# A second layer normalisation carried as one factor per token through a graph layer's first stages

## The chip, the cores and the metric

The kernel runs on one core of one Trainium2 chip. The metric is the device time of one execution in microseconds (us), as the median of several runs. A core has five engines that run side by side and meet at semaphores: TensorE (PE, matrix products and transposes), VectorE (DVE), ScalarE (ACT), GpSimd (POOL) and SyncE (SP, which here only issues DMA transfers). 16 DMA engines move data between memory and the core.

## The reference

A layer over 1250 nodes with 512 features, 41250 sorted edges, a linear-attention mix and a mixture of 32 experts. What matters here is that two branches start from the same normalised rows, and that the mix normalises them once more:

```python
xn = _layernorm(x, axis=-1)                      # (x - mean) / sqrt(var + 1e-5)
x = x + _L0_gnn_ref(xn, edge_index, ...) + _L0_mix_ref(xn[None], ...)[0]
x = x + _L0_ffn_ref(_layernorm(x, axis=-1)[None], ...)[0]

def _L0_mix_ref(x, norm_gamma, w_qkv, w_out, out_gamma):
    x = layer_norm(x, norm_gamma)                # (x - mu) * rsqrt(var + 1e-5) * gamma
    qkv = jnp.einsum('bnc,fc->bnf', x, w_qkv)
    q, k, v = jnp.split(qkv, 3, axis=-1)         # then into 8 heads of 64
    q = jax.nn.softmax(q, axis=-1) * scale       # over the 64 features of a head
    k = jax.nn.softmax(k, axis=-2)               # over the 1250 tokens
    context = jnp.einsum('bhnd,bhne->bhde', k, v)
    out = jnp.einsum('bhde,bhnd->bhne', context, q)
    out = jnp.einsum('bnf,cf->bnc', out.transpose(...).reshape(...), w_out)
    return layer_norm(out, out_gamma)
```

Rows of xn already have mean 0 and variance v/(v + 1e-5), where v is the variance of the row of x. The second normalisation is therefore the factor 1/sqrt(v/(v + 1e-5) + 1e-5) for the token, times gamma for the feature.

## The kernel before

The tokens are 10 tiles of 125 rows (`xrow`, TOK = 125, NT = 10), features are four chunks of 128 (DC = 4). The program is a row of stages, each a block in which every engine has its own list of instructions; at the end of a block the engines meet, and nothing of the next block, its DMA issues included, starts before. The stages are: `stage_norm`; `stage_mix`, in three blocks; counting the edges (`stage_count`); then folding of weights, graph attention, a tail and the experts. Products keep float32 accuracy by splitting an operand into a high and a low part (`hi` in fp32r, `lo` the rest) and adding three products (`PARTS`: hi·hi, hi·lo, lo·hi).

`stage_norm` loads x in five DMAs of two tiles each (line 283, SP's queue) and the edge lists (`g_raw`, line 177, ACT's queue). DVE turns the edge lists into codes (`make_codes`, lines 190 to 196), takes the statistics of each tile (`bn_stats`, lines 305 and 117), works out for each of 20 windows which blocks of edges it spans (`make_spans`, lines 218 to 239), copies the turned codes (lines 245, 246), forms the inverse root (`inverse_root`, lines 127 to 131) and normalises the tiles in place (line 311). Then twelve units follow, one for a chunk of features and a group of up to four tiles: PE transposes into one of four PSUM banks (line 340), ACT copies the high part out (line 328), DVE subtracts for the low part (line 317), and only then is the bank free again. The result is `xnT`, which the graph branch uses later.

The first block of `stage_mix` begins with its own loads (gamma, line 1784; the three 1 MB parts of `w_qkv`, line 1788; `w_out`, line 1790). DVE does statistics, inverse root and normalisation of all ten tiles again (lines 117 to 131 and 1799). Then 24 units of the same kind follow: twelve of the weights q, k, v (lines 1835, 1822, 1808; `wt`), twelve of x with gamma as factor (lines 1840, 1822, 1810; `xm_t`).

The second block is the keys and values: for four chunks of 128 features PE forms the keys for all tokens (`keys`, line 1983), ACT copies them out of PSUM (line 1884), DVE takes the maximum over the tokens (line 1925), ACT takes the exponential (line 1888), PE turns the result back (line 1991) and DVE copies it (`turn`, line 1932). Between them PE forms the values tile by tile (line 2006). The third block goes through the ten tiles: queries, their softmax, products, store.

## Time and profile before

| | |
|---|---|
| median of 3 runs | 1961.59 us (1961.11 to 1962.71) |
| the profiled execution, its own time | 1954.07 us |
| its span in the profile | 1952.2 us |
| PE busy | 1670.6 us (86%) |
| DVE busy | 1069.7 us (55%) |
| ACT busy | 485.2 us (25%) |
| mean granted clock of PE | 0.933 |

The span runs from the first to the last instruction in the profile; times of rows are counted from its start. A row of the timeline gives start, length, engine, line, operation, output<-input, count, and in brackets how long the engine stood idle before and for whom it waited. Equal instructions that follow each other are merged into one row; they overlap a little, so length over count is their pitch, and a single one's mean duration is a little longer. PE is pipelined, and a busy PE isn't a PE at its peak. "PEld" is its weight load, "SPq" a DMA issue. The granted clock is 1.0 at 2.4 GHz and 0.5 at 1.2 GHz.

### The profile page before, as it was taken

How to read it: one execution, taken by the hardware profiler on the slowest of the kernel's cores; microseconds unless marked ns; L12 is line 12 of the kernel's file. 1: busy time of each engine (PE TensorE's matmuls, PEld its weight loads, DVE VectorE, ACT ScalarE, POOL GpSimd, SP SyncE). 2: the span in 40 equal slices, each digit the busy share in tenths (PEclk: the TensorE clock that was granted, in tenths of full speed). 3: DMA queues.
4: the chain of work that ended last, by engine and by line, in shares of the span. 5: the costliest groups of instructions: out<-in, count | busy, mean ns of one | idle time of the engine just before them, and what ended most of it. 6: DMA issues, size and time to landing. Idle time of an engine off the chain costs nothing. (4 is left out here: it accounts for less than half of the span.)

```text
span 1952.2 us, 25758 instructions
## 1 busy us (share of the span) xinstructions
PE 1670.6 (86%) x8998; PEld 1359.8 (70%) x8998; DVE 1069.7 (55%) x2348; ACT 485.2 (25%) x828; POOL 191.5 (10%) x177
## 2 busy tenths in 40 slices
PE   2889557888999979999999999999998754888886
PEld 2677323335888769988899889888987644767664
DVE  7425689996554245545545545455576653443442
ACT  1422100003333021212212212122233322433432
POOL 0000340000000034410000000000001121111111
PEclk9899869997999989999999999999999976988998
DMA  2100350002552133312011111110112254888885
GB/s 102 44 1 22 129 168 22 17 18 90 182 185 100 60 107 99 103 58 85 23 45 51 56 48 46 42 47 23 66 42 66 56 184 152 260 257 257 268 260 155
DMA packets 98892, 194.92 MB, mean 100 GB/s; under 512 B 8512, under 2 KB 11328, under 8 KB 98768
## 3 DMA queue, kind: packets, MB, share of 16 engines
q1 hardware_dynamic: 74305, 147.72, 22.5%
q0 software_dynamic: 11136, 19.79, 4.5%
q10 hardware_dynamic: 13391, 26.64, 4.0%
q8 instruction: 34, 0.56, 0.1%
q14 instruction: 26, 0.21, 0.0%
HBM read 146.38 MB, written 50.28 MB: 101 GB/s over the span
## 5 line engine op out<-in xcount | busy, mean ns | idle before, releaser
L461 PE MATMUL c_acc<-c_src_hot,c_dst_hot 125*128 125x313 bf16 x852 | 151.9, 317 | 67.9 <-DVE c_src_hot L431 63.4
L461 PEld LDWEIGHTS c_acc<-c_src_hot,c_dst_hot 125*128 125x128 bf16 x852 | 64.7, 107 | 155.2 <-DVE c_src_hot L431 137.4
L431 DVE TENSOR_SCALAR c_src_hot<-g_side_no,g_col 125x625 bf16<-125x625 f16 x426 | 165.9, 447 | 0.1
L2363 DVE TENSOR_TENSOR e_down_lo<-e_weights,e_down_hi 128x512 fp32r<-128x512 f32 x128 | 79.9, 686 | 108.9 <-ACT e_down_hi L2315 108.9
L1447 ACT ACTIVATE a_score<-a_score,a_shift 125x1254 f32<-125x1254 f32 x40 | 53.8, 1345 | 303.7 <-DVE a_shift L1538 303.7
L2422 PEld LDWEIGHTS e_mid_bank<-e_rows_t,e_weights 128*128 128x128 f32 x1024 | 122.1, 196 | 8.6 <-ACT e_rows_t L2302 4.8
L2422 PE MATMUL e_mid_bank<-e_rows_t,e_weights 128*128 128x98 f32 x1024 | 121.2, 278 | 4.5 <-ACT e_rows_t L2302 4.5
L1642 PE MATMUL a_bank_c<-xnT_hi,a_query_w_hi 128*128 (+1 forms) x320 | 93.9, 293 | 8.6 <-DVE a_query_w_lo L1504 8.6
L1642 PE MATMUL a_bank_c<-xnT_lo,a_query_w_hi 128*128 (+1 forms) x320 | 91.9, 287 | 0.0
L1642 PE MATMUL a_bank_c<-xnT_hi,a_query_w_lo 128*128 (+1 forms) x320 | 91.7, 286 | 0.0
L1683 PE MATMUL a_bank_b<-a_value_hi,a_prob_t_hi 125*125 125x512 f32 x200 | 81.4, 407 | 0.0
L1683 PE MATMUL a_bank_a<-a_value_hi,a_prob_t_hi 125*125 125x512 f32 x200 | 81.2, 406 | 0.0
L1683 PE MATMUL a_bank_b<-a_value_lo,a_prob_t_hi 125*125 125x512 f32 x200 | 80.6, 403 | 0.0
L1683 PE MATMUL a_bank_b<-a_value_hi,a_prob_t_lo 125*125 125x512 f32 x200 | 80.0, 400 | 0.0
L1683 PE MATMUL a_bank_a<-a_value_hi,a_prob_t_lo 125*125 125x512 f32 x200 | 79.6, 398 | 0.0
L1683 PE MATMUL a_bank_a<-a_value_lo,a_prob_t_hi 125*125 125x512 f32 x200 | 79.6, 398 | 0.0
L2293 POOL DMA_INDIRECT acc_dram<-e_out,e_rows x32 | 52.3, 1633 | 265.2 <-DMA acc_dram<-e_out,e_rows 152.7
L1543 DVE SCALAR_TENSOR_TENSOR a_score<-a_count,a_score 125x1254 f32<-125x1254 uint16 x40 | 59.6, 1491 | 20.8 <-ACT a_score L1447 20.7
L1642 PEld LDWEIGHTS a_bank_c<-xnT_hi,a_query_w_hi 128*128 128x128 f32 x320 | 63.6, 199 | 9.0 <-DVE a_query_w_lo L1504 9.0
L2315 ACT ACTIVATE e_down_hi<-e_weights 128x512 fp32r<-128x512 f32 x128 | 69.7, 618 | 0.0
L429 DVE TENSOR_TENSOR c_dst_hot<-c_dst_no,g_code 125x384 bf16<-125x384 f16 x142 | 59.6, 419 | 16.6 <-PE c_acc L461 9.5
L1560 DVE SCALAR_TENSOR_TENSOR a_hold<-a_bank_b,a_inv_den,a_hold 125x512 f32<-125x512 f32 x18 | 13.5, 751 | 99.4 <-PE a_bank_b L1683 99.4
(397 smaller groups left out, 3901.0 us busy)
## 6 DMA issues: line engine op xcount, KB each, us to landing
e_weights<-in_L_ffn_W SPq DMA_DIRECT2D x64, 1024.0 KB, 8.7
a_count<-counts_dram SPq DMA_DIRECT2D x40, 305.2 KB
a_hold<-hidden_dram ACTq DMA_DIRECT2D x18, 500.0 KB
hidden_dram<-a_hold ACTq DMA_DIRECT2D x15, 500.0 KB
slots_in_dram<-c_zero_rows SPq DMA_DIRECT2D x1, 6296.5 KB
e_rows<-slots_in_dram SPq DMA_DIRECT2D x32, 196.8 KB
f_query_raw<-in_L_gnn_Wq SPq DMA_DIRECT2D x4, 1024.0 KB, 5.1
f_key_raw<-in_L_gnn_Wk SPq DMA_DIRECT2D x4, 1024.0 KB, 7.3
```

The lines of the kernel that those rows point to most:

```text
L429: dve.tensor_tensor(dst_hot[:, ring, :, :], dst_no[:, w, :, :], codes, ALU.is_equal)
L431: dve.tensor_scalar(src_hot[:, ring, k, :], edges.side_no[:, :], edges.col[:, bass.ds(r * SUB + k, 1)], None, ALU.is_equal).then_inc(hot_r ...
L461: ins = pe.matmul(acc[w % 2][:, i, 0:cols.stop - cols.start], dst_hot[:, ring, :, k], src_hot[:, ring, k, cols], start=opens and k == 0, s ...
L1447: act.activation(score[t][:, :], score[t][:, :], ACT.Exp, bias=shift[:, t:t + 1], scale=SCALE).then_inc(exp_done, 1)
L1543: dve.scalar_tensor_tensor(score[t][:, :], count[t][:, :], 1.0, score[t][:, :], ALU.mult, ALU.mult, accum_out=den[:, t:t + 1]).then_inc(we ...
L1560: dve.scalar_tensor_tensor(held[:, t, :], bank[0:TOK, 0, :], inv_den[:, t:t + 1], held[:, t, :], ALU.mult, ALU.add).then_inc(added, 1)
L1642: ins = pe.matmul(half(bank_c, m), query_w[x][:, c, P * m:P * (m + 1)], xnT[y][:, c, bass.ds(g * GRP, GRP)], start=(c == 0 and n == 0), st ...
L1683: ins = pe.matmul(pair[t][0:TOK, 0, :], prob_t[x][:, s, TOK * t:TOK * (t + 1)], value[y][:, s, :], start=(s == 0 and n == 0), stop=(s == N ...
L2293: pool.indirect_dma_start(out=acc_rows[:, :], out_offset=bass.IndirectOffsetOnAxis(ap=rows[e % RING][:, D + 1:ROW].bitcast(U32), axis=0), ...
L2315: act.activation(down_t[k % 2][0][:, c, :], down[k][:, c, :], ACT.Copy).then_inc(down_hi, 1)
L2363: ins = dve.tensor_tensor(down_t[k % 2][1][:, c, :], down[k][:, c, :], down_t[k % 2][0][:, c, :].bitcast(F32), ALU.subtract)
L2422: ins = pe.matmul(mid_bank[k % 2][:, CAP * h:CAP * (h + 1)], up[k][:, c, P * h:P * (h + 1)], rows_t[k % 2][:, c, :], start=(c == 0), stop= ...
```

## The change

`stage_norm` and the first block of `stage_mix` become one block. A new class `MixInputs` holds the weights and issues their loads; they are queued on SP behind x. The second statistics, the second inverse root over the rows and the second normalisation are gone: from the variance and the inverse root at hand DVE forms `again_in` = v·rstd² + 1e-5 for all tokens at once, ACT its root, and `inverse_root` the factor `scale` (125 x 10). The products of the mix now take `xnT` (the graph branch's transposed rows) instead of `xm_t`, and gamma goes into the weights as they are split. The factor per token is applied to the products: for the keys along the row of tokens by DVE as it copies them out of PSUM (`scale_row`, the factor spread over 128 partitions by ten small products on PE), for the values as the scale of ACT's copy, for the queries as the scale of ACT's exponential. Twelve units of x instead of 24, twelve of weights as before and three for `scale_row` make 27. x is loaded in ten DMAs (120 and 5 rows of each pair of tiles); the first four tiles are normalised as soon as they are there; `make_spans` moves into the block of keys and values, ahead of the first `top`.

```diff
--- before.py
+++ after.py
...
+    def copy_codes(self, dve):
+        dve.wait_ge(self.reach_spread, 1)
+        dve.tensor_copy(self.reach_row[:, :], self.reach_bank[0:NW, 0:2 * NEB]).then_inc(self.reach_copied, 1)
...
+class MixInputs:
+
+    FEAT = MIX_HEADS * MIX_DIM
+    Q, K, V = 0, 1, 2
...
+        self.wt = [[b.sb(f"m_wt_{i}_{k}", [P, DC, self.FEAT], F32R) for k in ("hi", "lo")] for i in "qkv"]
+        self.shared = b.sb("m_shared", [P, NT * D])
+        self.raw = [self.shared[:, 2048 * i:2048 * (i + 1)].rearrange("p (c n) -> p c n", c=DC) for i in range(2)]
+        self.w_out_raw = b.sb("m_w_out_raw", [P, DC, self.FEAT])
+        self.scale = b.sb("m_scale", [TOK, NT])
+        self.scale_row = b.sb("m_scale_row", [P, N])
...
+    EARLY, REST = slice(0, 4), slice(4, NT)
...
+        units = ([("x", 0, c) for c in range(DC)] + [("w", inputs.K, c) for c in range(DC)]
+                 + [("x", g, c) for g in (1, 2) for c in range(DC)]
+                 + [("w", w, c) for w in (inputs.V, inputs.Q) for c in range(DC)] + [("s", g, 0) for g in range(3)])
...
             for g in range(NG):
-                sp.dma_start(xrow[:, 2 * g:2 * g + 2, :], view[:, 2 * g:2 * g + 2, :]).then_inc(x_loaded[g], 16)
-            edges.move_spans(sp)
-            sp.wait_ge(edges.span_loaded, 16)
+                for rows in (slice(0, SPLIT), slice(SPLIT, TOK)):
+                    sp.dma_start(xrow[rows, 2 * g:2 * g + 2, :], view[rows, 2 * g:2 * g + 2, :]).then_inc(x_loaded[g], 16)
+            inputs.load(sp, inputs.K, 0)
+            inputs.load(sp, inputs.V, 1)
+            sp.wait_ge(turned, 2 * DC)
+            inputs.load(sp, inputs.Q, 0)
+            inputs.load_out(sp)
...
+            tile_stats(EARLY)
+            normalize(EARLY, 0)
             edges.make_codes(dve)
-            for t in range(4):
-                if t % 2 == 0:
-                    dve.wait_ge(x_loaded[t // 2], 16)
-                dve.bn_stats(stats[:, t, :], xrow[:, t, :])
-            edges.make_spans(dve)
-            node_stats(dve, link, xrow, stats, mean_var, root_in, x_loaded, 4).then_inc(var_ready, 1)
-            dve.wait_ge(root_ready, 1)
-            inverse_root(dve, link, root_in[:, :], root[:, :], scratch[:, :], rstd[:, :])
-            for t in range(NT):
-                dve.tensor_scalar(xrow[:, t, :], xrow[:, t, :], mean_var[:, t, 0:1], rstd[:, t:t + 1],
-                                  ALU.subtract, ALU.mult).then_inc(row_ready, 1)
-            for u, (g, c) in enumerate(units):
-                n = TOK * len(tile_parts(g))
-                cols = slice(500 * g, 500 * g + n)
-                dve.wait_ge(hi_ready, u + 1)
-                dve.tensor_tensor(xnT_lo[:, c, cols], bank[u % 4][:, 0:n], xnT_hi[:, c, cols].bitcast(F32),
-                                  ALU.subtract).then_inc(lo_ready, 1)
+            low(0, DC)
+            tile_stats(REST)
+            edges.copy_codes(dve)
+            normalize(REST, 1)
+
+            link(dve.tensor_tensor(again_in[:, :], mean_var[:, :, 1], rstd[:, :], ALU.mult))
+            link(dve.tensor_tensor(again_in[:, :], again_in[:, :], rstd[:, :], ALU.mult))
+            link(dve.tensor_scalar(again_in[:, :], again_in[:, :], EPS, None, ALU.add))
+            dve.sem_inc(again_ready, 1)
+            low(DC, 2 * DC)
+            dve.wait_ge(again_root_ready, 1)
+            inverse_root(dve, link, again_in[:, :], again_root[:, :], scratch[:, :], inputs.scale[:, :])
+            dve.sem_inc(scale_ready, 1)
+            low(2 * DC, 6 * DC)
...
+            high(0, DC)
+            act.wait_ge(var_ready, 2)
+            act.activation(root[:, REST], root_in[:, REST], ACT.Sqrt).then_inc(root_ready, 1)
+            act.wait_ge(gamma_ready, 1)
+            high(DC, 2 * DC)
+            act.wait_ge(again_ready, 1)
+            act.activation(again_root[:, :], again_in[:, :], ACT.Sqrt).then_inc(again_root_ready, 1)
+            high(2 * DC, len(units))
...
+                        pe.wait_ge(scale_ready, 1)
+                        for j, t in enumerate(tile_parts(i)):
+                            ins = pe.matmul(bank[u % 4][:, TOK * j:TOK * (j + 1)],
+                                            inputs.scale[:, t:t + 1].to_broadcast([TOK, P]), ident[0:TOK, 0:TOK],
+                                            start=True, stop=True)
...
+            turn(0, DC)
             edges.turn(pe, ident)
-            for u, (g, c) in enumerate(units):
-                if u >= 4:
-                    pe.wait_ge(lo_ready, u - 3)
-                pe.wait_ge(row_ready, tile_parts(g)[-1] + 1)
-                for i, t in enumerate(tile_parts(g)):
-                    ins = pe.transpose(bank[u % 4][:, TOK * i:TOK * (i + 1)], xrow[:, t, P * c:P * (c + 1)],
-                                       ident[0:TOK, 0:TOK])
-                ins.then_inc(turned, 1)
+            turn(DC, len(units))
...
-def stage_mix(nc, xrow, ident, w_qkv, w_out, norm_gamma, mixed, mixed_norm):
-
-
-    FEAT = MIX_HEADS * MIX_DIM
-    with ExitStack() as outer:
-        b = Buffers(nc, outer)
-        xm_t = [b.sb(f"m_xm_t_{k}", [P, DC, N], F32R) for k in ("hi", "lo")]
...
-            units = [("w", i, c) for i in range(3) for c in range(DC)] + [("x", g, c) for g in range(3) for c in range(DC)]
...
+                if u < TURNS:
+                    act.activation(value[:, u, :], src[0:TOK, :], ACT.Copy, scale=scale[:, u:u + 1]).then_inc(row_hi, 1)
...
+            key_part(0)
...
+            def top(f):
+                dve.wait_ge(key_done, f + 1)
+                for part, cols in wide(key_bank[f % 2], slice(0, P)):
+                    out, by = key_exp[f % 2][:, cols], scale_row[:, cols]
+                    if cols.start == 0:
+                        out, by = out.rearrange("p (b n) -> p b n", n=500), by.rearrange("p (b n) -> p b n", n=500)
+                    ins = dve.tensor_tensor(out, part, by, ALU.mult)
+                ins.then_inc(key_copied, 1)
+                dve.wait_ge(key_copied, f + 1)
+                dve.tensor_reduce(key_top[:, f:f + 1], key_exp[f % 2][:, :], AX.X, ALU.max,
+                                  negate=True).then_inc(top_ready, 1)
...
+            edges.make_spans(dve)
+            top(0)
...
-                def key_part(f):
-                    act.wait_ge(key_done, f + 1)
-                    for part, cols in wide(key_bank[f % 2], slice(0, P)):
-                        out = key_exp[f % 2][:, cols]
-                        ins = act.activation(out.rearrange("p (b n) -> p b n", n=500) if cols.start == 0 else out,
-                                             part, ACT.Copy)
-                    ins.then_inc(key_copied, 1)
-                    act.wait_ge(top_ready, f + 1)
...
+                act.activation(query[t % 2][:, :], query[t % 2][:, :], ACT.Exp, scale=scale[:, t:t + 1]).then_inc(exp_done, 1)
```

The order of DVE's instructions in the first stage before, from the copies of the edge codes on (`n_` names belong to `stage_norm`, `m_` names to the mix), the rows ahead of these being codes, four statistics and spans:

```order
L117 BN_STATS n_stats<-xrow 125x6 x6
L120 BN_AGGR n_mean_var<-n_stats 125x2 x10
L122 TENSOR_SCALAR n_root_in<-n_mean_var 125x10
L127 RECIPROCAL n_rstd<-n_root 125x10
...
L311 TENSOR_SCALAR xrow<-xrow,n_mean_var,n_rstd 125x512 x10
L317 TENSOR_TENSOR xnT_lo<-n_bank,xnT_hi 128x500 x8
L317 TENSOR_TENSOR xnT_lo<-n_bank,xnT_hi 128x250 x4
```

All ten tiles went through the statistics before the first was normalised. DVE's order in the merged stage, from its first normalisation to its end (line numbers of the changed kernel):

```order
L370 TENSOR_SCALAR xrow<-xrow,n_mean_var,n_rstd 125x512 x4
L181 CAST g_row<-g_raw 110x750
...
L379 TENSOR_TENSOR xnT_lo<-n_bank,xnT_hi 128x500 x4
L359 BN_STATS n_stats<-xrow 125x6 x6
...
L370 TENSOR_SCALAR xrow<-xrow,n_mean_var,n_rstd 125x512 x6
L396 TENSOR_TENSOR n_again_in<-n_mean_var,n_rstd 125x10
...
L381 SCALAR_TENSOR_TENSOR m_wt_k_lo<-n_bank,n_gamma,m_wt_k_hi 128x512 x4
L114 RECIPROCAL m_scale<-n_again_root 125x10
...
L379 TENSOR_TENSOR xnT_lo<-n_bank,xnT_hi 128x500 x4
L379 TENSOR_TENSOR xnT_lo<-n_bank,xnT_hi 128x250 x4
L381 SCALAR_TENSOR_TENSOR m_wt_v_lo<-n_bank,n_gamma,m_wt_v_hi 128x512 x4
L381 SCALAR_TENSOR_TENSOR m_wt_q_lo<-n_bank,n_gamma,m_wt_q_hi 128x512 x4
```

The codes and the units of the first four tiles now stand between the two parts of the statistics, and the weights' units stand among those of x. In the block of keys and values the head of DVE's list is now this (before, it began with two TENSOR_REDUCE of line 1925, then the COPY of line 1932):

```order
L221 TENSOR_SCALAR g_over<-g_reach_row,g_window 20x110
...
L242 CAST g_span_int<-g_span 20x2
L1936 TENSOR_TENSOR m_key_exp<-m_key_bank,m_scale_row 128x1000
L1936 TENSOR_TENSOR m_key_exp<-m_key_bank,m_scale_row 128x250
L1939 TENSOR_REDUCE m_key_top<-m_key_exp 128x1
```

The spans, 18 instructions, stand ahead of the first keys, and each maximum has two multiplications in front of it that ACT's two copies of line 1884 were before.

## Rows read from the trace of the kernel before

**Rows 1.** Busy time by stage: us (instructions) per engine, granted clock, DMA share, GB/s.

```profile
0.00:39.20 39.20, 9.83 (x50) 7.43 (x50) 25.91 (x74) 7.58 (x14) 1.69 (x11) 1.00 0.21 74
39.20:68.30 29.10, 16.18 (x89) 12.60 (x89) 26.96 (x61) 13.55 (x25) 0.00 (x1) 0.69 0.41 145
68.30:156.80 88.50, 78.19 (x412) 65.36 (x412) 19.38 (x30) 24.64 (x43) 0.98 (x2) 0.97 0.00 1
```

**Rows 2.** Timeline of DVE in the first stage.

```profile
7.61 0.55 DVE L190 CAST g_row<-g_raw 110x750 f32<-110x750 int32 x1 [7.61 <-DMA g_raw<-in_dst]
...
9.95 0.54 DVE L196 SCALAR_TENSOR_TENSOR g_code_row<-g_row,g_upper 110x375 f32<-110x375 f32 x1
...
12.63 1.29 DVE L305 BATCH_NORM_STATS2 n_stats<-xrow 125x6 f32<-125x512 f32 x2 [0.94 <-DMA xrow<-in_x]
13.83 0.30 DVE L218 TENSOR_SCALAR g_over<-g_reach_bank,g_window 20x110 f32<-20x110 f32 x1
...
18.22 0.48 DVE L246 TENSOR_SCALAR g_code<-g_turn 125x330 f16<-125x330 f32 x1
...
24.70 1.29 DVE L117 BATCH_NORM_STATS2 n_stats<-xrow 125x6 f32<-125x512 f32 x2 [2.67 <-DMA xrow<-in_x]
26.02 0.78 DVE L120 BATCH_NORM_AGGREGATE n_mean_var<-n_stats 125x2 f32<-125x6 f32 x10
...
27.29 0.22 DVE L127 RECIPROCAL n_rstd<-n_root 125x10 f32<-125x10 f32 x1 [0.28 <-ACT n_root L324]
...
28.36 4.65 DVE L311 TENSOR_SCALAR xrow<-xrow,n_mean_var,n_rstd 125x512 f32<-125x512 f32 x10
...
32.93 6.12 DVE L317 TENSOR_TENSOR xnT_lo<-n_bank,xnT_hi 128x500 fp32r<-128x500 f32 x12
```

**Rows 3.** Timeline of the second stage, all engines, and the first instruction after it.

```profile
39.35 0.27 SPq L1784 DMA_DIRECT2D m_gamma_in<-in_L_mix_norm_gamma  x1
39.38 6.03 DVE L117 BATCH_NORM_STATS2 m_stats<-xrow 125x6 f32<-125x512 f32 x10 [0.33 <-PEq L257]
...
40.66 0.26 PE L1828 MATMUL m_gamma_bank<-ident,m_gamma_in 4*128 4x4 f32 x1 [2.47 <-DMA m_gamma_in<-in_L_mix_norm_gamma]
...
53.25 2.49 DVE L1808 TENSOR_TENSOR m_wt_q_lo<-m_bank,m_wt_q_hi 128x512 fp32r<-128x512 f32 x4 [0.74 <-ACT m_wt_q_hi L1822]
...
68.31 0.92 PEld L1983 LDWEIGHTS m_key_bank<-m_xm_t_hi,m_wt_k_hi 128*128 128x128 f32 x3 [1.58 <-issue]
```

**Rows 4.** SP queue's packets, MB, share of 16 engines: 5 to 20, then 51 to 53 us.

```profile
q1 hardware_dynamic: 919, 1.82, 31.5%
```

```profile
q1 hardware_dynamic: 376, 0.77, 99.9%
```

**Rows 5.** Windows at the start, columns as in the first group.

```profile
0.00:1.75 1.75, 0.00 (x0) 0.00 (x0) 0.00 (x0) 0.00 (x0) 0.90 (x10) 1.00 0.00 0
10.00:20.00 10.00, 1.76 (x8) 1.34 (x6) 8.47 (x28) 0.00 (x0) 0.00 (x0) 1.00 0.33 126
```

**Rows 6.** Groups of DVE by shape: busy us, mean ns of one, idle before.

```profile
L1810 DVE SCALAR_TENSOR_TENSOR m_xm_t_lo<-m_bank,m_gamma,m_xm_t_hi 128x500 fp32r<-128x500 f32 x8 | 5.3, 728 | 0.0
L317 DVE TENSOR_TENSOR xnT_lo<-n_bank,xnT_hi 128x500 fp32r<-128x500 f32 x8 | 4.8, 668 | 0.0
```

**Rows 7.** Timeline of PE's weight loads for transposes in the second stage.

```profile
45.03 3.28 PEld L1835 LDWEIGHTS m_bank<-ident,m_shared 128*128 128x128 f32 x16 [4.20 <-DMA m_shared<-in_L_mix_w_qkv]
...
59.57 0.41 PEld L1840 LDWEIGHTS m_bank<-ident,xrow 125*128 125x128 f32 x4 [0.18 <-DVE m_wt_v_lo L1808]
```

**Rows 8.** Timeline around the third chunk of keys: copy, maximum, next keys.

```profile
109.02 1.27 ACT L1884 ACTIVATE m_key_exp<-m_key_bank 128x1000 f32<-128x1000 f32 x2 [9.28 <-PE m_key_bank L1983]
110.33 1.46 DVE L1925 TENSOR_REDUCE m_key_top<-m_key_exp 128x1 f32<-128x1250 f32 x1 [8.53 <-ACT m_key_exp L1884]
...
113.30 0.83 PE L1983 MATMUL m_key_bank<-m_xm_t_hi,m_wt_k_hi 128*128 128x500 f32 x3 [3.23 <-DVE m_shared L1932]
```

**Rows 9.** Window at the start of the keys, columns as in the first group.

```profile
67.80:74.60 6.80, 6.26 (x19) 5.32 (x20) 0.22 (x1) 0.00 (x0) 0.98 (x2) 0.52 0.00 1
```

More of the change, by code:

```diff
@@ L165, in open @@
         self.reach_spread = tmp.sem("g_reach_spread")
+        self.reach_copied = tmp.sem("g_reach_copied")
         self.span_ready = tmp.sem("g_span_ready")
@@ new lines, in normalize, with low @@
+            def normalize(tiles, part):
+                dve.wait_ge(root_ready, part + 1)
+                inverse_root(dve, link, root_in[:, tiles], root[:, tiles], scratch[:, tiles], rstd[:, tiles])
+                for t in range(tiles.start, tiles.stop):
+                    dve.tensor_scalar(xrow[:, t, :], xrow[:, t, :], mean_var[:, t, 0:1], rstd[:, t:t + 1],
+                                      ALU.subtract, ALU.mult).then_inc(row_ready, 1)
+            def low(first, last):
+                for u in range(first, last):
+                    kind, i, c = units[u]
+                    (hi, lo), n = place(kind, i, c)
+                    dve.wait_ge(hi_ready, u + 1)
+                    if kind == "x":
+                        ins = dve.tensor_tensor(lo, bank[u % 4][:, 0:n], hi.bitcast(F32), ALU.subtract)
+                    else:
+                        ins = dve.scalar_tensor_tensor(lo, bank[u % 4][:, 0:n], gamma[:, c:c + 1], hi.bitcast(F32),
+                                                       ALU.mult, ALU.subtract)
+                    ins.then_inc(lo_ready, 1)
@@ L324, in _, with high @@
-            act.activation(root[:, :], root_in[:, :], ACT.Sqrt).then_inc(root_ready, 1)
-            for u, (g, c) in enumerate(units):
-                n = TOK * len(tile_parts(g))
-                act.wait_ge(turned, u + 1)
-                act.activation(xnT_hi[:, c, 500 * g:500 * g + n], bank[u % 4][:, 0:n],
-                               ACT.Copy).then_inc(hi_ready, 1)
+            def high(first, last):
+                for u in range(first, last):
+                    kind, i, c = units[u]
+                    parts, n = place(kind, i, c)
+                    act.wait_ge(turned, u + 1)
+                    act.activation(parts[0], bank[u % 4][:, 0:n], ACT.Copy,
+                                   scale=gamma[:, c:c + 1] if kind == "w" else 1.0).then_inc(hi_ready, 1)
```

824 lines of the change are left out of this document (395 added, 429 removed).

## The prediction

> **What bounds the kernel now.** I first read the busy time by stage, because the stages are separated by barriers and a stage's worth can only be read inside it. In the table [rows 1] the reader is to see that the first two stages, up to 68.3 us where the first keys start [rows 3], are DVE's: it is busy 25.91 of 39.2 us and then 26.96 of 29.1, while PE and ACT stay at about half or below. The stage of keys and values is the other way round: PE 78.19 of 88.5 us, DVE 19.38, ACT 24.64. The page's 86% for PE over the whole span therefore says nothing about the place of the change.
>
> Then I read DVE's timeline in the first stage [rows 2], for what its 13 us without work are. It sits idle until the edge lists land at 7.61, then waits for tiles of x; the second pair of tiles is there at 12.63, the fifth at 24.70. From 24.70 on nothing but DVE's own work ends any wait for long: statistics, aggregation, a root, normalisation, twelve units. In the second stage [rows 3] DVE repeats statistics and normalisation on all ten tiles, and the weights, whose loads are issued only after the barrier, are split behind that. So the two stages are one chain: x lands, DVE works, barrier, DVE works again. Nothing behind them overlaps it, since each later block waits at its barrier; what is saved before the first keys is saved in the end.
>
> **How long the merged stage takes.** I count from T, the landing of the second pair of tiles, with the old pitches in the new order, since DVE is never far from busy after that.
>
> T first. On the SP queue the 125-row loads kept 31.5% of 16 DMA engines busy, which is 5.0 engines, and the 128-row loads 99.9%, all 16 [rows 4]. The former moved 126 GB/s [rows 5], 25 for each engine. 125 is 5 x 25 and 128 is 16 x 8, so I read the number of engines as a divisor of the rows, and 120 = 15 x 8 rows as 15 engines, some 375 GB/s. Ahead of the second pair's end lie two pairs of 125x2x512 floats (1.02 MB) and both edge lists of 110x375 words (0.33 MB): 1.35 MB, 3.6 us. No byte moves before 1.75 [rows 5], and a small load needed 1.3 us from issue to use (39.35 to 40.66, [rows 3]): 6.7. Ten issues instead of five stand on SP's queue, so I take T = 7.0. The bounds are 6.7 and the old 12.63.
>
> The Trainium skill, page "DMA: Bandwidth & Descriptors", section "Why a DMA increments its semaphore by 16 and not by 1", says that a transfer uses the largest number of engines up to 16 that divides the rows: 5 for 125 and 15 for 120. The trace agrees for 125 (31.5% of 16) and 128 (99.9%); no run here shows 120 yet.
>
> From T on DVE does, in its new order [rows 2, 3]:
> - two tiles' statistics 1.29, aggregation of four tiles 0.31 (0.78 for ten), from there to the first normalised tile 1.56 (26.80 to 28.36: addition, ACT's root, inverse root), four tiles 4 x 0.465 = 1.86: 5.0;
> - the codes, 7.61 to 10.49: 2.9;
> - all twelve low parts of x: 6.1;
> - six tiles' statistics 6 x 0.603 = 3.6, aggregation 0.5, addition 0.2, three copies of at most 0.48 that also cover ACT's root 1.3, inverse root 1.07 (27.29 to 28.36), six tiles 2.8: 9.5;
> - three linked 125x10 steps for the factor at a fifth of an inverse root each, 0.6, and its inverse root 1.07: 1.7;
> - twelve low parts of weights. The old pitch is 2.49/4 = 0.62; with gamma they become the two-operation form, which on 128x500 costs 728 instead of 668 ns [rows 6]: 12 x 0.68 = 8.2.
>
> Sum 33.4. Behind DVE's last low part ACT still has to finish the three copies of the factor's row. Two copies of 1250 columns took 1.27 [rows 8], three perhaps 1.6, of which 0.7 lie beside DVE's last unit: 0.9. The barrier costs 0.3 [rows 3]. PE's four transposes of a unit need 0.82 at the half clock and 0.41 at the full one [rows 7], against DVE's 0.68 or less: if PE stayed at half for the last 16 units, DVE would wait about 2.0 in all, if not, nothing; I take 1.0. The first keys then start at 7.0 + 33.4 + 0.9 + 0.3 + 1.0 = 42.6 instead of 68.3: **25.7 us earlier**.
>
> What I cost at nothing there: the second pair of statistics and normalisations are simply gone (10.7 us of DVE, [rows 2, 3]: 6.03 and the 4.65 of an equal pass). Also free are the loads of w_qkv and w_out, now queued behind x: 2 MB at some 380 GB/s end near 17 us, and DVE first needs a key weight 20 us after T; without that cover they would cost the second stage's old wait of 4.2 us [rows 7].
>
> **The stage of keys and values.** The spans (13.83 to the last copy at 18.22, some 4.4 us [rows 2]) stand in front of the first maximum. They run while PE forms the first keys, 36 products, of which the first 19 took 6.26 us [rows 9]; nobody waits. Their small DMA moves with them and is used one stage later. If keys were ready at once, this would cost 4.4. The multiplication from PSUM replaces ACT's copy: 1.27 for 1250 columns there, and on DVE 2.5 times the pitch of 0.58 for 500 columns, 1.5. It matters once, where the fourth keys wait 3.23 us for the bank that DVE frees behind the third maximum [rows 8]: +0.2. Elsewhere DVE has 69 us to spare. ACT loses 5 us of copies, but it isn't the bound, so no gain; bounds 0 and 4 x 0.3. The scale on the values' copies and the queries' exponentials lengthens ACT, which is three quarters idle: 0 to 0.1 each at the fill of the third block, +0.2 together. The page "VectorE: DVE Perf Modes" of the Trainium skill (Specifications) speaks against moving this copy: VectorE sits closer to SBUF, ScalarE to PSUM. It gives no price, and the trace has 1.27 against my 1.5.
>
> **Sum.** -25.7 + 0.4 = -25.3 us. The profiled execution took 1954.07 us, so 1928.8; the median of the runs shown is 7.5 us higher, 1961.59, so I forecast **1936.3 us**.
>
> **Rivals.**
> - *x comes no faster* (chance 0.12). For it: no row shows a 120-row load, and twice as many issues share the queue. Then T = 12.63; the six late tiles are first asked for at T + 10.2 = 22.9, their last pair at 25.3, when it has landed (24.70), so nothing more is lost. 5.6 us less gain: 1941.9.
> - *The keys start at the full clock* (0.17). Now PE runs its first keys at half speed: 0.52 granted over 6.8 us [rows 9], worth 3.1. The old stage ended on units of two transposes, the new one ends on eight units of four, which ran at full speed at 59.6 [rows 7]. Against it: the factor's ten small products and the barrier leave PE idle just before. Gives 1933.2.
> - *Slower: the clock stays at half through the keys and values* (0.02). PE's work there at the full clock, 78.2 - 6.3 = 72 us [rows 1, 9], would double: 2008. It turns the sign once more than 25.3 us of it runs at half speed. Against it: before, the half clock held for these 6.8 us alone (0.97 granted over the whole stage, [rows 1]), and the products are the same.
> - *Nothing changes* (0.01): a wait that I don't see, 25 us long, would have to take the place of DVE's passes; nothing in the first 68 us is as long as that except x.
>
> **How the numbers follow.** The forecast itself has 0.68: T between 6.7 and 8, PE's waits 0 to 2.0, the half clock at the keys a few us longer or shorter by where it falls, together 1933.5 to 1940. Reaching to the fuller clock below and most of the slow x above, 8 in 10 lie in 1930 to 1943. About 0.2% (4 us) is what a measurement here tells from no change; every case but two is far beyond it: faster 0.97, same 0.01, slower 0.02.
>
> **What would show it.** In the changed kernel's profile: SP's queue at about 15 of 16 engines while x loads and the second pair's statistics starting near 7 (wrong if near 12.6); the merged stage's DVE without a wait over 1 us after that; the first key weights loaded at 41 to 44; a granted clock near 0.5 for the first 6 us of keys; the wait of the fourth keys at 3.2 to 3.8; the stage of keys and values 88 to 89 us long, and the third block as long as before. The forecast is wrong if the units behind the factor wait on one another at more than 0.85 each, or if a stage behind the mix doesn't move up with the rest.

## The result and the profile after

The changed kernel took 1932.61 us (median of 4 runs, 1930.51 to 1933.54); the kernel before, on the same chip, 1962.15 us (4 runs, 1961.11 to 1965.34). The ratio is 0.9845, 95% interval 0.9828 to 0.9862: 29.5 us less. The forecast was 1936.3 us. The profiled execution took 1932.7 us, its span is 1931.0 us.

The windows of the changed kernel, by stage, and the first 6.8 us of its keys; the columns are those of [rows 1]:

```profile
0.00:45.90 45.90, 21.49 (x119) 18.38 (x120) 33.51 (x84) 16.99 (x32) 1.73 (x12) 0.85 0.55 155
45.90:52.70 6.80, 6.80 (x35) 5.90 (x36) 3.56 (x18) 1.25 (x1) 1.08 (x2) 1.00 0.00 0
45.90:133.30 87.40, 76.73 (x413) 64.28 (x413) 29.04 (x56) 20.41 (x35) 1.08 (x2) 0.98 0.00 1
```

One stage of 45.9 us stands where two took 68.3 [rows 1]; DVE works 33.5 us in it instead of 52.9. The first keys now run at a granted clock of 1.00, 35 products in 6.8 us, where it was 0.52 and 19 products [rows 9].

The merged stage in the timeline, DVE and the ends on ACT and PE, answering to [rows 2] and [rows 3]:

```profile
5.59 1.29 DVE L359 BATCH_NORM_STATS2 n_stats<-xrow 125x6 f32<-125x512 f32 x2 [2.85 <-DMA xrow<-in_x]
9.61 1.29 DVE L359 BATCH_NORM_STATS2 n_stats<-xrow 125x6 f32<-125x512 f32 x2 [2.73 <-DMA xrow<-in_x]
...
17.43 2.43 DVE L379 TENSOR_TENSOR xnT_lo<-n_bank,xnT_hi 128x500 fp32r<-128x500 f32 x4
19.77 3.65 DVE L359 BATCH_NORM_STATS2 n_stats<-xrow 125x6 f32<-125x512 f32 x6
...
30.11 2.73 DVE L381 SCALAR_TENSOR_TENSOR m_wt_k_lo<-n_bank,n_gamma,m_wt_k_hi 128x512 fp32r<-128x512 f32 x4 [0.59 <-DVE n_again_in L398]
...
38.71 3.23 DVE L381 SCALAR_TENSOR_TENSOR m_wt_v_lo<-n_bank,n_gamma,m_wt_v_hi 128x512 fp32r<-128x512 f32 x4 [0.74 <-ACT m_wt_v_hi L416]
41.85 2.72 DVE L381 SCALAR_TENSOR_TENSOR m_wt_q_lo<-n_bank,n_gamma,m_wt_q_hi 128x512 fp32r<-128x512 f32 x4
...
45.90 0.81 PE L1998 MATMUL m_key_bank<-xnT_hi,m_wt_k_hi 128*128 128x500 f32 x3 [0.75 <-PEq L283]
```

T, the second pair of tiles, is at 9.61. After it no bracket holds a wait above 0.74: the six late tiles at 19.77 find x there, and no weight is late. The chain ends on DVE at 44.57 (41.85 + 2.72).

A second profile of the changed kernel (after_again, below) has T later and its first keys nevertheless at 45.56. The lines are its T, then a window over the units of values and queries, first of the profile above, then of after_again; the granted clock is the third number from the end:

```profile
10.34 1.28 DVE L359 BATCH_NORM_STATS2 n_stats<-xrow 125x6 f32<-125x512 f32 x2 [3.21 <-DMA xrow<-in_x]
```

```profile
36.00:43.00 7.00, 6.89 (x39) 5.92 (x40) 5.87 (x11) 5.70 (x11) 0.00 (x0) 0.70 0.00 0
```

```profile
36.00:43.00 7.00, 6.43 (x44) 4.66 (x45) 6.56 (x13) 6.21 (x12) 0.00 (x0) 1.00 0.01 2
```

From T to the first keys it takes 36.3 us above and 35.2 there. In the former PE's transposes of the value weights ran in part at the half clock, and DVE waited for them.

DMA in the changed kernel while x loads. First the queues between 2 and 10 us (packets, MB, share of 16 engines), then two windows, of x with the edge lists and of weights behind it, whose last two columns are DMA share and GB/s:

```profile
q1 hardware_dynamic: 758, 1.46, 78.1%
q10 hardware_dynamic: 242, 0.33, 18.4%
```

```profile
6.00:8.00 2.00, 0.00 (x0) 0.00 (x0) 0.88 (x2) 0.00 (x0) 0.00 (x0) 1.00 1.03 228
...
18.00:20.00 2.00, 2.00 (x11) 1.31 (x10) 2.00 (x5) 0.75 (x2) 0.00 (x0) 1.00 0.98 374
```

With the edge lists' queue all 16 engines are busy, against 5 of 16 before [rows 4], but they move 228 GB/s where the 128-row weights move 374 at the same share.

The third chunk of keys of the changed kernel, as in [rows 8]:

```profile
83.73 1.52 DVE L1936 TENSOR_TENSOR m_key_exp<-m_key_bank,m_scale_row 128x1000 f32<-128x1000 f32 x2 [7.26 <-PE m_key_bank L1998]
85.29 1.46 DVE L1939 TENSOR_REDUCE m_key_top<-m_key_exp 128x1 f32<-128x1250 f32 x1
...
88.26 1.41 PE L1998 MATMUL m_key_bank<-xnT_hi,m_wt_k_hi 128*128 128x500 f32 x3 [3.48 <-DVE m_shared L1946]
```

The multiplication takes 1.52 and the fourth keys wait 3.48. Their first three products then take 1.41, where three at the full clock take some 0.74: this execution has a stretch at the half clock here.

### The profile page after: what moved, and what is told of

Its sections match the earlier page's. It is cut to its first block and busy times, and to the rows that moved or that the text cites. A ratio compares the mean times of both kernels' runs of the same rounds, so it can differ in the third digit from the quotient of the medians.

```text
span 1931.0 us, 25668 instructions
## 1 busy us (share of the span) xinstructions
PE 1664.2 (86%) x8978; PEld 1356.3 (70%) x8978; DVE 1060.1 (55%) x2323; ACT 477.2 (25%) x812; POOL 189.7 (10%) x177
## 5 line engine op out<-in xcount | busy, mean ns | idle before, releaser
L2310 POOL DMA_INDIRECT acc_dram<-e_out,e_rows x32 | 52.6, 1643 | 267.0 <-DMA acc_dram<-e_out,e_rows 186.8
L1679 DVE SCALAR_TENSOR_TENSOR a_hold<-a_bank_b,a_inv_den,a_hold 125x512 f32<-125x512 f32 x18 | 13.5, 751 | 99.4 <-PE a_bank_b L1802 99.4
```

Of the source, the lines that this page charges most:

```text
L2310: pool.indirect_dma_start(out=acc_rows[:, :], out_offset=bass.IndirectOffsetOnAxis(ap=rows[e % RING][:, D + 1:ROW].bitcast(U32), axis=0), ...
```

## The experiments

The table has all kernels by landmarks of their traces: the first product of the keys, the length of the keys' stage (to the first query) with its granted clock, and the first product of the experts' `e_mid_bank` with the time from there to the last one. "Single" is one run. Each ratio is to the kernel before, run beside it, whose median was 1964.9 for before_again, after_again, x_125_rows and x_two_queues, 1958.8 for before_split, factor_alone, x_last and x_128_rows, 1957.8 for early_loads, spans_first and edges_behind, and 1962.2 for weights_pieces. Between these groups only the ratios can be compared, not the microseconds.

| kernel | us | ratio, 95% | keys | stage, clock | experts, length |
|---|---|---|---|---|---|
| before | 1962.15 | | 68.3 | 88.6, 0.97 | 1639.0, 287.7 |
| before_again | 1964.19 | 0.9984 to 1.0017 | 68.8 | 89.0, 0.96 | 1642.7, 292.7 |
| after | 1932.61 | 0.9828 to 0.9862 | 45.9 | 87.4, 0.98 | 1615.2, 290.4 |
| after_again | 1936.64 | 0.9843 to 0.9891 | 45.6 | 85.9, 1.00 | 1613.9, 295.6 |
| before_split | 1959.44 | 0.9978 to 1.0022 | 64.6 | 91.8, 0.93 | 1640.8, 289.2 |
| factor_alone | 1951.53 | 0.9948 to 0.9974 | 59.3 | 88.9, 0.96 | 1631.6, 290.1 |
| early_loads | 1945.4 single | | 52.6 | 89.2, 0.96 | 1625.9, 292.0 |
| spans_first | 1930.01 single | | 48.6 | 86.0, 1.00 | 1617.5, 285.0 |
| x_last | 1939.7 | 0.9846 to 0.9918 | 45.3 | 91.6, 0.93 | 1621.6, 293.1 |
| x_125_rows | 1947.82 | 0.9892 to 0.9944 | 52.6 | 87.5, 0.98 | 1622.0, 299.8 |
| x_two_queues | 1941.4 | 0.9854 to 0.9902 | 45.4 | 87.5, 0.98 | 1616.2, 299.4 |
| x_128_rows | 1932.12 | 0.9814 to 0.988 | 43.4 | 86.0, 1.00 | 1612.7, 294.2 |
| edges_behind | 1929.56 | 0.9834 to 0.9874 | 43.8 | 87.4, 0.98 | 1613.9, 288.9 |
| weights_pieces | 1931.44 single | | 42.8 | 86.0, 1.00 | 1611.4, 293.1 |

**Both kernels once more**, unchanged, since the two profiles differ by 21.2 us and the medians by 29.5.

> The kernel before, unchanged, profiled once more. The two profiles shown differ by 21.2 us, the medians by 29.5, so 8 us are not in the pair of traces. Theory A: the stages up to the experts repeat to within 0.5 us (first keys at 68.3, first up-product of the experts at 1639.0) and the experts' stage alone differs from execution to execution, by up to some 8 us; this profile's span then lies between 1950 and 1964 and the whole difference to 1952.2 stands behind the first up-product. Theory B: the earlier stages vary by as much; the first up-product then moves by more than 2 us. Ratio 1.00.

> The changed kernel, unchanged. First keys at 45.9 and first up-product of the experts at 1615.2 within 0.5 us by theory A, anything behind by up to 8 us. By the traces the change is worth 23.8 us up to the experts, so if the rest is chance the ratio tends to 0.988 over many runs; if the median difference of 29.5 is the change's own, to 0.985.

The groups of the experts' up-product, first for the kernel before, then for its second profile: count, durations, first and last start.

```profile
L2422 PE MATMUL e_mid_bank<-e_rows_t,e_weights x1024: 245/275/532, 1639.0 to 1926.7; 128*128 128x98 f32 x171
```

```profile
L2422 PE MATMUL e_mid_bank<-e_rows_t,e_weights x1024: 245/275/531, 1642.7 to 1935.4; 128*128 128x98 f32 x171
```

The spans are 8.4 us apart, of which 5.0 lie between these two times and 3.7 before them. The first keys repeat to 0.4 us (68.3 and 68.8, 45.9 and 45.6), as theory A has it, but the experts' start doesn't: it moved by 3.7 and by 1.3 us, which was the sign of theory B. So the stages between vary too, and the experts' stage most: over all 14 profiles it took 285.0 to 299.8 us, long and short ones with each kind of kernel. A profile's end is therefore no measure of an edit in the first 70 us, and the experts' start is one to some 4 us only; the first keys are the good landmark. By the experts' start the change is worth 23.8 us (1639.0 to 1615.2) in the first pair of profiles and 28.8 in the second. By the first keys, that is in the first two stages, it is worth 22.4 and 23.2. What the second pair has beyond that lies in the stage of keys and values (89.0 to 85.9 us, at 0.96 and 1.00 of the clock) and in the third block (77.6 to 75.8).

**The pieces of x.** First the old 125-row loads in the changed kernel, with the key weights cut into 120 and 8 rows instead, to see whether the rate goes with x or with the number of rows.

```diff
-                for rows in (slice(0, SPLIT), slice(SPLIT, TOK)):
-                    sp.dma_start(xrow[rows, 2 * g:2 * g + 2, :], view[rows, 2 * g:2 * g + 2, :]).then_inc(x_loaded[g], 16)
-            inputs.load(sp, inputs.K, 0)
+                sp.dma_start(xrow[:, 2 * g:2 * g + 2, :], view[:, 2 * g:2 * g + 2, :]).then_inc(x_loaded[g], 16)
+            for rows in (slice(0, SPLIT), slice(SPLIT, P)):
+                sp.dma_start(inputs.raw[0][rows, :, :], rows_of[rows, :, :]).then_inc(inputs.raw_loaded[0], 16)
```

> The changed kernel with the old loads of x (125 rows, five DMAs), and the key weights in pieces of 120 and 8 rows behind it. Of the loads: the second pair of tiles lands at 12.6 instead of 9.6, first keys at 48.9 instead of 45.9, 3.0 us slower. Why 120-row pieces moved only some 230 GB/s with all engines busy: theory 1, the 120-row shape itself (engines writing to the same part of the on-chip memory at a time), then the key weights in 120 rows move at some 230 GB/s too; theory 2, something about x or the start of the program, then the key weights move at some 370 as before. Either way they are in time for the key units at 30 us.

Its window while the key weights load, and DVE's timeline at the last pair of x:

```profile
18.00:24.00 6.00, 5.60 (x26) 4.70 (x26) 5.93 (x12) 2.35 (x4) 0.00 (x0) 1.00 1.01 182
```

```profile
29.86 1.29 DVE L360 BATCH_NORM_STATS2 n_stats<-xrow 125x6 f32<-125x512 f32 x2 [3.80 <-DMA xrow<-in_x]
```

With the key weights in 120 rows under way all engines are busy and 182 GB/s move. The last pieces of x share this window, so it speaks for the rows, and not for x, without settling it; weights_pieces below has 120 rows by themselves. Because the weights ran beside the end of x, its last pair came at 29.86 instead of 24.70 [rows 2], and the keys started 6.7 us later than in the changed kernel, where 3.0 had been expected. Of that, 3.1 is T (12.68); the rest goes with DVE's waits for the late pairs, the longest the 3.80 here.

**Two queues**: rows 0 to 63 on SP's queue, 64 to 123 on ACT's; the edge lists stand behind the second pair on ACT's.

```diff
-                for rows in (slice(0, SPLIT), slice(SPLIT, TOK)):
+                for rows in (slice(0, 64), slice(124, TOK)):
...
+            for g in range(NG):
+                act.dma_start(xrow[64:124, 2 * g:2 * g + 2, :], view[64:124, 2 * g:2 * g + 2, :]).then_inc(x_loaded[g], 16)
```

> The changed kernel with x in pieces of 64 rows on SP's queue and 60 rows on ACT's at the same time, and the last row by itself; the edge lists go behind the second pair of tiles. Theory 1 (the shape: with both halves of the rows under way at once the engines no longer write to the same part): x moves at 300 GB/s or more, the second pair of tiles lands near 7 and the first keys start at 43 to 44, 2 to 3 us sooner. Theory 2: x stays near 230 GB/s, and the first keys at 45.5 to 46.5.

The window of x:

```profile
6.00:8.00 2.00, 0.00 (x0) 0.00 (x0) 1.20 (x2) 0.48 (x1) 0.00 (x0) 1.00 1.02 207
```

No faster: T = 10.18, between the 9.61 and 10.34 of the changed kernel, and keys at 45.4. A second queue is not what is missing.

**128 rows**: each tile but the last is loaded with three unread rows beside its 125.

```diff
+                for t in (2 * g, 2 * g + 1):
+                    for rows in ((slice(0, P),) if t < NT - 1 else (slice(0, SPLIT), slice(SPLIT, TOK))):
+                        sp.dma_start(x_all[rows, t, :], x[TOK * t + rows.start:TOK * t + rows.stop, :]).then_inc(x_loaded[g], 16)
```

> The changed kernel with x loaded tile by tile in pieces of 128 rows (the three rows too many belong to the next tile and are never read; the last tile comes as 120 and 5 rows). If the shape of the piece sets the rate, 128 rows move at some 375 GB/s also here, at the start of the program: the second pair of tiles lands near 7 instead of 9.6, and the first keys start at 43 to 43.5, 2.5 us sooner than the 45.6 to 45.9 of the changed kernel. If x or the start of the program is slow whatever the shape, the rate stays near 230 GB/s and the first keys at 45.5 to 46. Ratio 0.984 to 0.986 or as the changed kernel.

The window of x, and T:

```profile
6.00:8.00 2.00, 0.00 (x0) 0.00 (x0) 0.20 (x1) 0.00 (x0) 0.00 (x0) 1.00 1.01 375
```

```profile
8.21 1.29 DVE L360 BATCH_NORM_STATS2 n_stats<-xrow 125x6 f32<-125x512 f32 x2 [2.01 <-DMA xrow<-in_x]
```

At 128 rows x moves at 375 GB/s. T = 8.21 is later than the 7 expected, and 1.4 to 2.1 us sooner than in the changed kernel; the keys at 43.4 are 2.2 to 2.5 us sooner, 35.2 behind T as in after_again. The edit also loads tile by tile and drops nearly all pieces of 5 rows; that the small pieces aren't the cause is seen below, where 64 rows are slow without any. The whole time is not told from that of the changed kernel.

**Weights in four shapes**, in the 128-row kernel. Which property of the rows counts, the engines or something behind them?

```diff
+    PIECES = {Q: (slice(0, 120), slice(120, P)), K: (slice(0, 64), slice(64, P)), V: (slice(0, P),)}
...
+        for rows in (slice(0, 112), slice(112, P)):
+            engine.dma_start(self.w_out_raw[rows, :, :], rows_of[rows, :, :]).then_inc(self.w_out_loaded, 16)
```

> The 128-row kernel with its four 1 MB weight loads cut at different rows, so that each piece's rate can be read by itself behind x: keys 64 + 64 rows, values 128 rows, queries 120 + 8 rows, w_out 112 + 16 rows. So far 128 rows moved at 375 to 380 GB/s, 120 rows at 206 to 245 with edge lists beside them and at 182 in a window of key weights, 64 and 60 rows side by side at 207 to 214. Theory (the DMA engines that work at one moment write through the same few ports of SBUF, so the rate is set by how many ports are written at a time): the Trainium skill, page SBUF — State Buffer, section on the DMA port swizzle, gives each of 16 ports two runs of 4 partitions, 32 rows apart. With equal runs of rows for each engine an estimate from this is 8 of 16 ports at a time for 64 rows, 7.5 for 120, about 12.4 for 112 rows. Of 375 that makes 188 GB/s for the key weights, 176 for the query weights, 290 for w_out, and 375 for the values. Rival 1 (only a number of engines below 16 is slow): 375 for 64 rows and for 112, about 200 for 120. Rival 2 (every piece that isn't 128 rows is slow): 180 to 230 for 64, 120 and 112 rows alike. First keys within 1 us of 43.4 in all cases, since the weights are due late.

Its windows of 64, 128, 120 and 112 rows, in this order (the first holds the end of x too):

```profile
11.00:18.00 7.00, 5.31 (x24) 4.59 (x25) 6.93 (x15) 2.36 (x4) 0.00 (x0) 1.00 1.05 183
18.00:20.00 2.00, 1.60 (x9) 1.36 (x8) 2.00 (x4) 0.00 (x0) 0.00 (x0) 1.00 0.98 339
25.00:29.00 4.00, 0.17 (x1) 0.17 (x2) 3.34 (x10) 0.21 (x1) 0.00 (x0) 0.56 1.04 222
30.00:33.00 3.00, 2.83 (x14) 2.24 (x12) 2.71 (x9) 2.28 (x4) 0.00 (x0) 0.62 0.99 237
```

Rival 1 falls: 64 rows keep all 16 engines busy and move 183 GB/s. Of the theory the 64 rows came out (188 expected), the 120 came faster than expected (222 for 176) and the 112 slower (237 for 290). Rival 2, 180 to 230 for all three, fits the 64 rows as well and the other two better. That the rows of a piece set the rate is shown; that they do so by ports is not.

**Edge lists behind the first pair**, in the 128-row kernel: a wait ahead of ACT's issue of the lists.

```diff
+            act.wait_ge(x_loaded[0], 32)
             edges.load(act)
```

> x is loaded as in the 128-row kernel (each tile but the last with three unread rows beside its 125), and in addition ACT issues the edge lists only when the first pair of tiles has landed. Theory (the first two pairs and the edge lists share the 16 DMA engines, and in the 128-row kernel the lists cost the second pair about 2 us): the second pair's statistics start near 6 instead of 8.2, the edge lists land by about 9, before DVE asks for the codes some 5 us behind the statistics, and the first keys start at 41.0 to 42.2 instead of 43.4; ratio to before 0.983 to 0.985. Rival (the lists come late and DVE waits for them, or the chain is held elsewhere): a wait of DVE for the edge lists over 0.5 us, first keys at 43 or later; ratio 0.984 to 0.987.

DVE's timeline, at the second pair and at the codes:

```profile
6.26 1.29 DVE L360 BATCH_NORM_STATS2 n_stats<-xrow 125x6 f32<-125x512 f32 x2 [0.18 <-DMA xrow<-in_x]
...
13.56 0.55 DVE L181 CAST g_row<-g_raw 110x750 f32<-110x750 int32 x1 [2.20 <-DMA g_raw<-in_dst]
```

Both halves of the argument can be read here: the second pair is 2.0 us sooner, and DVE then waits 2.2 us for the lists, issued at 4.72 and there at 13.5, while x and weights keep the engines full (a share of 1.01 to 1.06 from 4 to 14 us). The rival was right: the wait moved.

**What each part is worth.** The split of x alone, in the kernel before:

```diff
-                sp.dma_start(xrow[:, 2 * g:2 * g + 2, :], view[:, 2 * g:2 * g + 2, :]).then_inc(x_loaded[g], 16)
+                for rows in (slice(0, 120), slice(120, TOK)):
+                    sp.dma_start(xrow[rows, 2 * g:2 * g + 2, :], view[rows, 2 * g:2 * g + 2, :]).then_inc(x_loaded[g], 16)
```

> The kernel before with one part of the change alone: x in pieces of 120 and 5 rows. All of x is there near 15 instead of 24.7, so DVE's waits for tiles (4.5 us in all) go; the edge lists land later, near 9.5 instead of 7.6, since all engines now share them with x. First stage 2 to 3 us shorter, the rest as before: first keys at 65.5 to 66.5, ratio 0.9985 to 0.999. If the loads were the greater part of the change's gain, first keys would be below 60.

Keys at 64.6, 3.7 to 4.2 us sooner and more than expected: the lists didn't come later (DVE takes them at 7.57). The time is not told from before's; the interval reaches 4.3 us either way, so it neither shows these 4 us nor rules them out. In this profile the stage of keys had more of the half clock (0.93) and gave 3.2 back.

Then the whole change without the merge: the units of weights and their loads stand in a second block behind a barrier.

```diff
-        units = ([("x", 0, c) for c in range(DC)] + [("w", inputs.K, c) for c in range(DC)]
-                 + [("x", g, c) for g in (1, 2) for c in range(DC)]
-                 + [("w", w, c) for w in (inputs.V, inputs.Q) for c in range(DC)] + [("s", g, 0) for g in range(3)])
+        units = [("x", g, c) for g in range(3) for c in range(DC)] + [("s", g, 0) for g in range(3)]
...
+def stage_weights(nc, ident, inputs):
```

> The changed kernel with the merge undone: the first block holds x, its units and the factor, a second block loads the weights and turns them, as the kernel before did. This leaves the factor in place of the second normalisation, and the loads and order of x. By my sum the first block then ends 8 us sooner than the merged one (no weights' units), near 37.5; the second waits 5.7 us for its loads and needs 12 units of 0.7 to 0.85: first keys at 53 to 54. The merge is then worth 7 to 8 us and the factor with the loads some 15. If the merge is the greater part, the first keys start above 57.

And the same with the loads of keys' and values' weights moved into the first block, behind x:

```diff
+            inputs.load(sp, inputs.K, 0)
+            inputs.load(sp, inputs.V, 1)
```

> The kernel with the factor alone (merge undone), but the loads of the key and value weights are issued in the first block behind x; gamma, the query weights and w_out are still loaded in the second. Theory (what the two blocks lose against the merged one is mostly weights that DVE waits for, 3.8 for gamma, 6.2 for K, 4.4 for Q there): first keys at 47.5 to 51 instead of 59.3. Rival (the loss is the second block's own order and its barrier): 56 to 59.

DVE's waits up to the keys, of factor_alone and then of early_loads:

```profile
DVE m_wt_k_lo L480 <- ACT m_wt_k_hi L488: 6.2, 1, 6.2
DVE m_wt_q_lo L480 <- ACT m_wt_q_hi L488: 4.4, 1, 4.4
DVE w_gamma L476 <- PE w_gamma_bank L493: 3.8, 1, 3.8
```

```profile
DVE w_gamma L476 <- PE w_gamma_bank L493: 3.8, 1, 3.8
DVE m_wt_q_lo L480 <- ACT m_wt_q_hi L488: 3.0, 1, 3.0
DVE m_wt_k_lo L480 <- ACT m_wt_k_hi L488: 1.3, 1, 1.3
```

Without the merge the keys come at 59.3, not at the 53 to 54 expected: factor, split and moved spans together give 9.0 to 9.5 us, the merge 13.4 to 13.7, so the merge is the greater part. Half of it, 6.7, comes back when two of the loads alone are issued early; 52.6 is outside both expectations, nearer to the theory. What remains against the changed kernel, 6.7 to 7.0, is about as long as the waits for gamma and for the query weights, 3.8 + 3.0, which were still loaded behind the barrier. But gamma's load is issued only at 37.08, 2.2 us into DVE's wait for it, so ACT's tail and the barrier are part of this, and 1.3 for the key weights is left too; how much the loads and how much the second block itself cost was not tried apart.

**The spans back in the merged stage**, ahead of the late normalisation:

```diff
             edges.copy_codes(dve)
+            edges.make_spans(dve)
             normalize(REST, 1)
```

> The changed kernel with the spans put back into the merged block, ahead of the normalisation of the last six tiles. Theory (DVE bounds that block, so the move of the spans was worth their whole length): the first keys start 3.8 to 4.4 us later, at 49.6 to 50.2 (45.6 to 45.9 in the two profiles of the changed kernel). Rival (the spans are hidden behind waits of that block, which are some 6 us in all before them): 45.6 to 47. The stage of keys and values is as long as before the edit but for its granted clock.

T and DVE's first low part of the key weights:

```profile
9.89 1.29 DVE L359 BATCH_NORM_STATS2 n_stats<-xrow 125x6 f32<-125x512 f32 x2 [2.89 <-DMA xrow<-in_x]
...
33.84 2.73 DVE L381 SCALAR_TENSOR_TENSOR m_wt_k_lo<-n_bank,n_gamma,m_wt_k_hi 128x512 fp32r<-128x512 f32 x4 [0.16 <-DVE n_again_in L399]
```

The keys came at 48.6, 2.7 to 3.0 us later and less than expected. Counted from T they come 38.7 behind it, against 36.3 and 35.2 in the two profiles of the changed kernel. The spans take 3.9 us there, and DVE's gap ahead of the first low part of the key weights fell from 0.59 to 0.16, which leaves 3.5, the whole distance to after_again. So they bound this block, as the theory has it. What the gap is stays open; the weights' high part was ready at 26.7 in the changed kernel, 3.4 us before. (In its single run the experts took 285.0, the shortest of all.)

**The units of two transposes last**, as in the old stage, to bring back the half clock at the keys:

```diff
-                 + [("x", g, c) for g in (1, 2) for c in range(DC)]
-                 + [("w", w, c) for w in (inputs.V, inputs.Q) for c in range(DC)] + [("s", g, 0) for g in range(3)])
+                 + [("w", w, c) for w in (inputs.V, inputs.Q) for c in range(DC)]
+                 + [("x", g, c) for g in (1, 2) for c in range(DC)] + [("s", g, 0) for g in range(3)])
```

> The changed kernel with the units of the value and query weights ahead of the late units of x, so that the merged block ends on units of two transposes again, as the old one did. DVE's work is the same, so the first keys start within 1 us of 45.7. Clock theory (what PE did just before sets the clock of the first keys): they start at the half clock, and the stage of keys and values is 2 to 4 us longer, as before the change. Rival (the full clock at the first keys came by chance or from elsewhere): full clock, same length.

Windows ahead of its keys, of their whole stage and of a part of it:

```profile
40.00:45.30 5.30, 4.12 (x29) 3.11 (x29) 3.06 (x7) 3.48 (x10) 0.01 (x1) 1.00 0.02 3
45.30:136.90 91.60, 80.94 (x412) 68.28 (x413) 29.05 (x56) 20.41 (x35) 1.10 (x2) 0.93 0.00 1
...
84.00:108.00 24.00, 20.52 (x84) 16.82 (x83) 6.53 (x8) 4.81 (x7) 0.00 (x0) 0.86 0.00 1
```

The keys still started at the full clock, so the order of the units alone is not what decides it. The half clock came later in the stage instead and made it 91.6 long. The other kernels agree. before_split, which has the old order, began its keys at the full clock, and factor_alone, which ends on units of four transposes, began them at the half:

```profile
64.61 0.84 PE L1984 MATMUL m_key_bank<-m_xm_t_hi,m_wt_k_hi 128*128 128x500 f32 x3 [1.37 <-PEq L1749]
```

```profile
59.33 1.38 PE L2038 MATMUL m_key_bank<-xnT_hi,m_wt_k_hi 128*128 128x500 f32 x3 [1.83 <-PEq L449]
```

All nine profiles with the merged stage began the keys at the full clock. There PE stood idle for 0.75 us ahead of them and had just worked 2.5 us on the factor's row; in the other kernels it stood idle 1.37 or 1.83. No run tried these two apart from the rest.

## Why the forecast came out

The 1932.6 us lie in the range that was given eight chances in ten (1930 to 1943), and just below the 1933.5 to 1940 of the forecast itself. The mechanism held; that the sum came so near is in part luck, since terms that were wrong had opposite signs.

**The first stages.** The reading that DVE is the chain behind T, and that nothing later overlaps it, held: 22.4 us of the gain are there. Term by term, forecast and the timelines of the changed kernel's two profiles:

| | forecast | after | after_again |
|---|---|---|---|
| T | 7.0 | 9.61 | 10.34 |
| to the end of DVE's last low part, waits included | 34.4 | 35.0 (to 44.57) | 33.9 |
| ACT's tail and barrier | 1.2 | 1.3 | 1.3 |
| first keys | 42.6 | 45.9 | 45.6 |

The step that failed is T, with "some 375 GB/s" for 120 rows. Its first half, the number of engines as a divisor of the rows, is not contradicted by the busy queues (78.1% of 16 engines for SP's, 18.4 for the lists' beside it); the second, that each engine keeps its 25 GB/s, is: they moved 228 together. The rate is not all of it. At 375 GB/s, in x_128_rows, T is still 8.21, and only with the edge lists behind the first pair is it 6.26 (edges_behind). The sum gave the lists 0.33 MB at the full rate, an estimated 0.9 us; they cost 2.0.

The Trainium skill, page "SBUF — State Buffer", section "Door 1: The DMA port swizzle", says that a DMA's rate depends on how many of the 16 ports its partitions reach, and gives 64 rows 8 of them. The trace agrees for 64 rows (183 of 375 GB/s). By that same table of the Trainium skill 112 and 120 rows reach all 16 ports, and yet they moved 237 and 222, so this count alone does not explain them; nor was the estimate for 112 rows (290), which adds an assumption on how the engines' rows meet in time, borne out.

The rival "x no faster" (T = 12.63) lies on the other side of the measured T. x_125_rows has its T (12.68) but doesn't price it, because there the key weights in 120 rows also delayed the end of x.

Inside the chain the parts are near their prices: statistics to four normalised tiles 5.02 (5.0 forecast), codes 2.80 (2.9), six late tiles 9.18 (9.5), the factor 1.6 without its waits (1.7), weights 8.5 (8.2). With 6.2 for the low parts of x (6.1) that is 33.3, where 33.4 had been forecast. PE's waits were put at 1.0; the brackets above add up to 1.3 with two of 0.2 besides, 1.7, of which 0.59, behind the factor's last step, is no wait for PE. In after_again, where the value weights were turned at the full clock, the brackets hold 1.2.

**The cover.** The loads of weights were costed at nothing behind x, rightly; but what they would cost without cover was put at the old wait of 4.2 us, and factor_alone shows 14.4 us of DVE's waits, of which 2.2 are ACT's tail and the barrier. The old 4.2 was a wait of PE; DVE itself waited only 0.74 for the first of the weights [rows 3], because its second pass (6.03 of statistics and 4.65 of normalisation, [rows 2, 3]) ran during the loads. With the pass gone and the loads still behind the barrier they are uncovered; queued behind x in the merged stage they are covered again. This didn't enter the sum, because the change has both.

**Keys and values.** Multiplication 1.52 (1.5 forecast), the fourth keys' wait 3.48 (3.2 to 3.8), spans from 45.98 to 50.0 under PE's first keys, whose maximum is asked for at 53.0: as forecast. The clock was not: the rival's event came, full clock at the first keys. The stage came 1.2 us shorter instead of 0.2 longer, and not shorter by the rival's 3.1, since the stretch at the half clock from 88.3 on took part of it back; after_again, at 1.00 throughout, has 85.9. The rival's stated reason, the order of the units, fell with x_last. What makes the clock fall where it does is open. The third block was 75.8 us long where it had been 76.1; +0.2 had been forecast.

**The sum.** Up to the experts -25.3 was forecast and -23.8 measured in the first pair of profiles: T was 2.6 too low, the rest of the first stage 0.7, and the clock paid 1.4 and the third block 0.5 back. The median fell by 29.5 in one comparison (its interval is 27.1 to 33.7) and by 28.3 in the other (1964.93 to 1936.64, ratio 0.9867, 0.9843 to 0.9891, or 21.4 to 30.8 us), while the first two stages give 22.4 and 23.2. The 5 to 7 us between are only in part accounted for, by the clock in the keys' stage (1.2 and 3.1) and the third block (0.3 and 1.8). The rest is of the size of the scatter behind the mix, of which the experts' 285 to 300 us are the largest part, but that it is this scatter is not shown. The median of 1932.6 is therefore not evidence for the second rival's 1933.2.

## What to carry to other kernels

Before an operation is taken out, look what loads run beside it: the factor, with the split loads and the moved spans, was worth some 9 us with the weights loaded behind the barrier and 23 with the stages merged and the weights queued behind x. What the removal is worth by itself was not measured. Read the worth of an early edit at landmarks soon behind it, since a late stage can scatter the end by as much as the edit. Price a load by a measured row with the same number of partitions: all engines busy is not the same as full rate.

## What was not expected of the hardware

With all 16 DMA engines busy, pieces of 128 rows moved 375 GB/s, 112 rows 237, 120 rows 222 (228 for x beside the edge lists), 64 rows 183, and three unread rows beside 125 made x arrive sooner. The experts' stage varied between 285.0 and 299.8 us over 14 profiles, whatever the kernel. The stage of keys and values took 85.9 us at a granted clock of 1.00 and 91.8 at 0.93, and the half clock came at places that no edit here explains.
